# Relative attention on eight cores: position scores made and moved in half blocks of 64 queries, 576 columns wide, in place of blocks of 128 queries, 640 wide

**Profile.** How to read it: one execution, slowest core, us unless ns; L and a number is a source line. 1 busy time by engine, 2 the same in 40 slices (tenths; PEclk the granted TensorE clock), 3 DMA queues, 4 the chain that set the end, 5 groups by cost and what they waited for, 6 DMA issues and landing times. The chain is left out here.

```text
span 3045.7 us, 49708 instructions; the slowest of 8 cores (3005.8 to 3045.7 us)
## 1 busy us (share of the span) xinstructions
PE 2191.1 (72%) x17330; PEld 1272.0 (42%) x17330; DVE 2104.2 (69%) x3203; ACT 1783.5 (59%) x3536; POOL 1378.2 (45%) x837
## 2 busy tenths in 40 slices
PE   3678888887888875555555555568698898898955
PEld 1344444443444423333333333336355565555623
DVE  1466677666777742999999999931567576675741
ACT  1677788776777754555555555523466565565622
POOL 4345354544444122777777777710224233242320
PEclk7799999999999987999999999978799898998977
DMA  1999999999999901102011010020322223222100
GB/s 50 289 307 312 295 314 323 313 295 283 311 309 314 312 3 25 21 4 32 2 14 23 1 22 1 1 67 4 91 65 70 70 54 84 65 66 72 44 6 18
DMA packets 191108, 377.42 MB, mean 124 GB/s; under 512 B 19718, under 2 KB 38028, under 8 KB 188940
## 3 DMA queue, kind: packets, MB, share of 16 engines
q1 hardware_dynamic: 123276, 206.46, 24.8%
q10 hardware_dynamic: 67584, 167.78, 17.1%
HBM read 161.84 MB, written 168.03 MB: 108 GB/s over the span
## 5 line engine op out<-in xcount | busy, mean ns | idle before, releaser
L673 POOL TENSOR_TENSOR l1a_prob<-l1a_ex,l1a_rec 128x1024 f32<-128x1024 f32 x256 | 605.7, 2366 | 207.8 <-ACT l1a_rec L641 207.8
L611 DVE TENSOR_REDUCE l1a_total<-l1a_ex 128x128 f32<-128x1024 f32 x256 | 567.3, 2230 | 1.3 <-ACT l1a_ex L633 1.3
L1061 DVE CUSTOM_DVE_ANT_0 l0a_s<-l0a_cps_psum,l0a_rel 128x512 f32<-128x512 f32 x512 | 350.6, 685 | 307.3 <-PE l0a_cps_psum L929 163.7
L1026 ACT ACTIVATE l0a_pc<-l0a_pps_psum 128x640 f32<-128x640 f32 x512 | 357.9, 699 | 153.1 <-PE l0a_pps_psum L919 152.5
L633 ACT ACTIVATE l1a_ex<-l1a_s_psum 128x1024 f32<-128x1024 f32 x256 | 262.1, 1024 | 309.1 <-PE l1a_s_psum L567 309.1
L1019 ACT ACTIVATE l0a_ex<-l0a_s,l0a_ntop 128x512 f32<-128x512 f32 x512 | 365.8, 715 | 81.8 <-DVE l0a_ntop L1061 79.3
L567 PE MATMUL l1a_s_psum<-l1a_top,l1a_minus 128*128 128x512 bf16 x512 | 156.9, 389 | 353.4 <-DVE l1a_top L604 353.3
L604 DVE TENSOR_REDUCE l1a_top<-l1a_s_psum 128x128 bf16<-128x1024 f32 x256 | 378.5, 1479 | 25.9 <-PE l1a_s_psum L560 25.9
L1068 DVE COPY l0a_et<-l0a_tps_psum 128x512 f32<-128x512 f32 x512 | 353.1, 690 | 41.0 <-PE l0a_tps_psum L937 38.9
L937 PE MATMUL l0a_tps_psum<-model_ident,l0a_ex 128*128 128x128 f32 x2048 | 320.0, 281 | 2.9 <-DVE l0a_et L1068 1.9
L864 POOL TENSOR_SCALAR l0a_high<-l0a_x,l0a_marks 128x512 f16<-128x512 f32 x96 | 150.0, 1563 | 344.2 <-ACT l0a_x L993 344.2
(11 more groups left out here) (340 smaller groups left out, 4380.1 us busy)
## 6 DMA issues: line engine op xcount, KB each, us to landing
scratch<-l0a_pc ACTq DMA_DIRECT2D x128, 1280.0 KB, 10.0
l0a_rel<-scratch SPq DMA_DIRECT2D x128, 1024.0 KB, 10.1
l2fa_swappedk<-l2fa_rawk SPq DMA_DIRECT2D x192, 64.0 KB, 2.0
l2fa_swappedq<-l2fa_rawq SPq DMA_DIRECT2D x192, 64.0 KB, 2.0
l2f_wqkv<-in_L_ffn_Wqkv SPq DMA_DIRECT2D x6, 1536.0 KB
l2f_vev<-l2fa_v SPq DMA_DIRECT2D x48, 128.0 KB, 2.3
l1f_w<-in_L_ffn_w SPq DMA_DIRECT2D x16, 256.0 KB, 5.8
l2f_wo<-in_L_ffn_Wo SPq DMA_DIRECT2D x6, 512.0 KB
```

The costliest lines, as they stand in the source:

```text
L611: nc.vector.tensor_reduce(total[n % EXS][:], ex[n % EXS][:].rearrange("p b q -> p q b"), AX.X, ALU.add).then_inc(total_ready, 1)
L673: nc.gpsimd.tensor_tensor(prob[n % PROBS][:], ex[n % EXS][:], rec[n % EXS][:].rearrange("p (b q) -> p b q", b=1).broadcast_to([P, B, P]), ...
L1026: nc.scalar.activation(pc[g % KEPT][:, t, :], p_ps[:, first_col:first_col + WIN], ACT.Copy).then_inc(pc_ready, 1)
L1061: nc.vector.tensor_tensor_reduce(s[t][:], c_ps[t % 2][:], rel[g % RINGS][:, t, :], 1.0, 3.0e38, ALU.add, ALU.min, ntop[:, g % 2, t:t + 1]) ...
```

**Old kernel.**

| | us |
|---|---|
| median of 3 runs | 3042.47 |
| lowest and highest run | 3042.13, 3049.78 |
| profiled execution, span of its slowest core | 3045.7 |
| span of the other cores | 3005.8 to 3041.1 |
| first attention, about | 80 to 1070 |

**Reference program.**

```python
def _relative_shift(x):
    b, h, s, _ = x.shape
    x = jnp.pad(x, ((0, 0), (0, 0), (0, 0), (1, 0)))
    x = x.reshape(b, h, s + 1, s)
    return x[:, :, 1:, :].reshape(b, h, s, s)
...
pos = _sinusoid_pos_emb(S, D) @ Wp + bp
pos = pos.reshape(S, H, P).transpose(1, 0, 2)
content_score = jnp.einsum('bhsp,bhtp->bhst', q + u, k)
pos_score = jnp.einsum('bhsp,htp->bhst', q + v, pos)
pos_score = _relative_shift(pos_score)
score = (content_score + pos_score) / jnp.sqrt(jnp.float32(P))
weights = jax.nn.softmax(score, axis=-1)
out = jnp.einsum('bhst,bhtp->bhsp', weights, val)
```

**Modification.**

`HALF` is 64 and the window is 576 columns wide. The position columns of a block are made by TensorE in two halves of 64 queries, each over its own 576 columns, into the upper and the lower 64 partitions of the same PSUM place; a half's matmuls are cut where the next query's columns begin and at the end of the PSUM bank. The copy and the write to the scratch are the same instructions over 576 columns. A head is read back by two transfers, each of 64 partitions with all four blocks, and the waits count both.

```diff
--- before.py
+++ after.py
@@ -710,7 +710,8 @@
 AHEAD = 5
 RINGS = 3
 KEPT = 3
-WIN = S + P
+HALF = P // 2
+WIN = S + HALF
 EXS = 3
 OWNS = 3
 
@@ -837,7 +838,8 @@
         out_done = [sem(f"out_done{u}") for u in range(AHEAD)]
         rel_ready = [sem(f"rel_ready{u}") for u in range(RINGS)]
         rows = [scratch[u].rearrange("(t p c) -> p t c", p=P, c=WIN) for u in range(AHEAD)]
-        slanted = [bass.AP(scratch[u].tensor, P - 1, [[WIN - 1, P], [P * WIN, TB], [1, S]]) for u in range(AHEAD)]
+        slanted = [[bass.AP(scratch[u].tensor, HALF - 1 + r * HALF * WIN, [[WIN - 1, HALF], [P * WIN, TB], [1, S]]) for r in range(2)]
+                   for u in range(AHEAD)]
         sums_of = lambda u: vals[u][:].rearrange("p t (h c) -> p t h c", c=VC)
         at = lambda b: slice(b * S, (b + 1) * S)
         head_of = lambda g: (g // H, (g % H) // MEMBERS, g % MEMBERS)
@@ -898,13 +900,14 @@
                     sp.wait_ge(out_done[g % AHEAD], 16 * (g // AHEAD + 1))
                     if g >= RINGS:
                         sp.wait_ge(s_ready, TB * (g - RINGS + 1))
-                    sp.dma_start(rel[g % RINGS][:], slanted[g % AHEAD]).then_inc(rel_ready[g % RINGS], 16)
+                    for r in range(2):
+                        sp.dma_start(rel[g % RINGS][r * HALF:(r + 1) * HALF, :, :], slanted[g % AHEAD][r]).then_inc(rel_ready[g % RINGS], 16)
 
                 sp.wait_ge(zeroed, KEPT + GROUPS + 2)
                 for g in range(HEADS):
                     read(g)
                 for u in range(RINGS):
-                    sp.wait_ge(rel_ready[u], 16 * ((HEADS - u + RINGS - 1) // RINGS))
+                    sp.wait_ge(rel_ready[u], 2 * 16 * ((HEADS - u + RINGS - 1) // RINGS))
 
             @block.tensor
             def _(pe):
@@ -914,10 +917,18 @@
                         pe.wait_ge(split_ready, operand_at["qv", b, j] + 1)
                     if TB * g + t >= 1:
                         pe.wait_ge(pc_ready, TB * g + t)
-                    own = P * (t + 1)
-                    nc.tensor.matmul(p_ps[:, S - own:S], qv[j][:, t * P:(t + 1) * P], pos[g % H][:, 2 + S - own:2 + S], start=True, stop=True)
-                    nc.tensor.matmul(p_ps[:, S:S + WIN - own], qv[j][:, t * P + 1:(t + 1) * P + 1], pos[g % H][:, 1:1 + WIN - own],
-                                     start=True, stop=True).then_inc(p_ready, 1)
+
+                    split_col = S - P * (t + 1)
+                    for r in range(2):
+                        i0, rows = t * P + r * HALF, slice(r * HALF, (r + 1) * HALF)
+                        own, later = i0 + HALF, P * (t + 1)
+                        nc.tensor.matmul(p_ps[rows, split_col:split_col + own], qv[j][:, i0:i0 + HALF], pos[g % H][:, 2 + S - own:2 + S],
+                                         start=True, stop=True)
+                        for lo, hi in ((own, later), (later, WIN)):
+                            if lo < hi:
+                                done = nc.tensor.matmul(p_ps[rows, split_col + lo:split_col + hi], qv[j][:, i0 + 1:i0 + HALF + 1],
+                                                        pos[g % H][:, 1 + lo - own:1 + hi - own], start=True, stop=True)
+                    done.then_inc(p_ready, 1)
 
                 def content(g, t):
                     b, j, _ = head_of(g)
@@ -1028,7 +1039,7 @@
                 def write(g):
                     act.wait_ge(pc_ready, TB * (g + 1))
                     if g >= AHEAD:
-                        act.wait_ge(rel_ready[(g - AHEAD) % RINGS], 16 * ((g - AHEAD) // RINGS + 1))
+                        act.wait_ge(rel_ready[(g - AHEAD) % RINGS], 2 * 16 * ((g - AHEAD) // RINGS + 1))
                     act.dma_start(rows[g % AHEAD], pc[g % KEPT][:]).then_inc(out_done[g % AHEAD], 16)
 
                 act.wait_ge(zeroed, KEPT + GROUPS + 2)
@@ -1055,7 +1066,7 @@
                 def score(g, t):
                     dve.wait_ge(c_ready, TB * g + t + 1)
                     if t == 0:
-                        dve.wait_ge(rel_ready[g % RINGS], 16 * (g // RINGS + 1))
+                        dve.wait_ge(rel_ready[g % RINGS], 2 * 16 * (g // RINGS + 1))
                     if g >= 1:
                         dve.wait_ge(ex_ready, TB * (g - 1) + t + 1)
                     nc.vector.tensor_tensor_reduce(s[t][:], c_ps[t % 2][:], rel[g % RINGS][:, t, :], 1.0, 3.0e38, ALU.add, ALU.min,
```

**Predicted.** The prediction took the full DMA engines to bound the first attention, the rest of the kernel untouched. From 3042 us it took 44 for narrower rows and added 8 for TensorE's work and hand-over: 3006 us, range 2978 to 3046.

**After the run.** Run time went up by 0.67%.

| | before | after |
|---|---|---|
| median, us | 3049.79 (14 runs) | 3069.94 (14 runs) |
| lowest and highest run, us | 3042.13, 3122.74 | 3052.07, 3112.11 |
| profiled execution, slowest core, us | 3045.7 | 3052.3 |
| spans of the other cores in it, us | 3005.8 to 3041.1 | 3015.6 to 3045.7 |

The ratio is 1.0067 (95% interval 1.0037 to 1.0096): the kernel became slower by 0.7%, about 20 us, where 3006 us was forecast. The median of before is higher here than in the table ahead of the prediction because more runs have been added. The ratio leaves out runs in which one half of the chip was disturbed.

A forecast was written before the change was run, and what follows sets the result against it.

The forecast's parts named there:

- the cost of the reads: First attention, reading heads back: same bytes, only twice the issues, a read packet staying at 107 ns, so no cost.
- the 8 allowed for them: First attention, TensorE's added position columns and longer hand-over to the copy: some 8 us added to the total.
- the 44: First attention, scratch transfers: the 44 us subtracted in the sum for narrower written rows, from a range of 36 to 51.
- The bound: First attention: 16 full DMA engines set the pace, 7.69 us a head, 1.92 us a block; compute engines wait.
- The saving: First attention, writes to scratch: 64 of 640 columns fewer free 0.28 to 0.40 us a head, 36 to 51 us over 128 heads.
- The added products: First attention, TensorE: 512 more columns a block cost 0.225 us less 0.07 overlap, and should fit its 0.33 us idle.
- The rival: First attention: TensorE's idle time can't be filled, or reads into 64 partitions run slower; near 3085 us; slower had chance 0.16.

**Why the prediction was wrong.**

Forecast were 3006 us, 1.2% under the kernel before; measured was a ratio of 1.0067, 3069.94 us against 3049.79.

**The main cause: reading each head into two halves of 64 partitions took back what the narrower rows had saved.** The step that failed is the cost of the reads. The forecast held that they keep their bytes, that only the number of their issues doubles, and so that a read packet goes on taking 107 ns; it put the reads at nothing. Bytes and issues are as it said, and the issues are indeed free: with the old kernel's read cut into two transfers that each go to all 128 partitions, the ratio was 0.9998 (0.9971 to 1.0025). But each half read writes into half of the partitions, and its packets took 125 ns. The narrow rows alone, with the old products and one read of 128 partitions, took 0.9880 of before (0.9809 to 0.9951); with the half reads added they took 0.9987 (0.9961 to 1.0014), so the saving was gone; with the added products on top, which is the change, 1.0067 (1.0037 to 1.0096).

Three pairs of kernels that differ in the shape of the read alone give its price: 0.8% with the old rows and products (1.0081, 1.0042 to 1.0120), 1.5% in the change (1.0067 against 0.9913), 1.1% with narrow rows and the old products (0.9987 against 0.9880, with 0.8% either way). Each ratio is against the kernel before on the same chip; the kernels did not all run on one chip. With the read made whole the change gains, 0.9913 (0.9883 to 0.9943); with the products undone in its place it only comes out even. Of the 64 us between 3006 and 3070, the half reads make about 33 (0.9880 to 0.9987), the products 16 more than the 8 allowed for them, and the saving was 7 short of the 44; the other 8 are the median of before, 3042 us when the forecast was made and 3050 now.

The traces show it where only reads are in flight. First the kernel before at 601 to 604 us, then the kernel after at 632 to 636 us, both in the DMA view (packets, MB, share of 16 engines):

```profile
DMA packets 356, 0.71 MB, mean 238 GB/s; under 512 B 14, under 2 KB 14, under 8 KB 355
...
q1 hardware_dynamic: 355, 0.70, 92.0%
```

```profile
DMA packets 455, 0.89 MB, mean 222 GB/s; under 512 B 29, under 2 KB 29, under 8 KB 454
...
q1 hardware_dynamic: 454, 0.87, 99.6%
```

Into 128 partitions 238 GB/s moved while the engines were 92% busy, which would be 259 GB/s for full ones, and a packet took 0.920 x 3 us x 16 / 355 = 124 ns. Into 64 partitions 222 GB/s was all that full engines gave, and a packet took 0.996 x 4 x 16 / 454 = 140 ns. Single stretches scatter widely, so here are all of them: every 1 us of the 8 cores, 200 to 1000 us, in which read packets took at least 90% of the engines and write packets under 0.5%. Kernels that read into 128 partitions moved 254 to 277 GB/s in these on average (the middle four fifths in the kernel before lie between 170 and 344), and their median packet took 84 ns; the three that read into 64 moved 219 to 223 GB/s, with a median of 149 to 151 ns. Sixteen engines at 150 ns a packet of 2048 B make 218 GB/s. The Trainium skill, in "SBUF — State Buffer", section "Door 1: The DMA port swizzle", says that the first 64 partitions are reached through only 8 of the 16 ports of SBUF, with an asymptote of about 218 GB/s; the 219 to 223 GB/s here agree. The Trainium skill also says, in "DMA: Bandwidth & Descriptors", section "Rules for kernel authors", that two transfers to disjoint halves of the partitions serialize; that two half reads together moved no more than 223 GB/s fits that. The ports themselves show in no trace here. What halving the partitions cost in this mix is far less than half: on average a packet of such stretches took 151 to 154 ns in place of 119 to 129.

**The bound: right, but not all of it.** It was said that full DMA engines pace the first attention, 1.92 us a block on the slowest core. They were at 98.8% before and at 101.5% after (means over cores; the share is a sum of packet times, so it can pass 100%). Taking load off them did shorten the time (0.988 with the narrow rows alone). But undoing the added products shortened it too (1.0067 to 0.9987) with the engines as full, at 102%, so TensorE's work was part of the pace.

**The saving: right in size, by two misses that cancel in part.** Forecast were 0.28 to 0.40 us of the DMA engines a head and 36 to 51 us in all, from write packets that would take 112 to 115 ns in place of 124 and reads that would stay at 107. With the narrow rows alone, the engines' time (share times us a block, over all cores) fell from 1.863 to 1.760 us a block, 0.41 us a head, and the kernel took 0.988 of before (0.981 to 0.995), about 37 us less. But its write packets took 104 ns, and its read packets 112: the writes gained more than was said and the reads lost some. In the change the half reads took this back and more: 1.924 us of the engines a block, which is 0.16 more than with one read (1.762). The row pitch does not explain that, since both kernels have it.

**The added products: rightly sized as work, mis-sized as time.** Forecast were 0.225 us of TensorE a block less 0.07 of overlap, an amount that no row of the trace before supports, and 8 us of the total (0.3%). TensorE's busy time grew from 1.578 to 1.732 us a block, by 0.154. In the changed kernel they cost 0.8%, some 24 us: the step from 0.9987 (0.9961 to 1.0014), measured with the old products, to 1.0067 (1.0037 to 1.0096). This is the second cause of the loss. With one whole read it is the step from 0.988 to 0.991, 0.3%, which the interval of the first does not tell from nothing, and alone with wide rows 1.0018 (0.9995 to 1.0040). Here is where the extra time sits on TensorE, from the timelines of one block, after and then before (start us, us):

```profile
607.77 0.38 PE L940 MATMUL l0a_cps_psum<-l0a_own_k,l0a_qu 128*128 128x512 f16 x1
608.08 0.41 PE L925 MATMUL l0a_pps_psum<-l0a_pos,l0a_qv 128*64 128x448 f16 x2
608.29 0.23 PE L929 MATMUL l0a_pps_psum<-l0a_pos,l0a_qv 128*64 128x64 f16 x3
608.45 0.65 PE L948 MATMUL l0a_tps_psum<-model_ident,l0a_ex 128*128 128x128 f32 x4
```

```profile
606.50 0.38 PE L929 MATMUL l0a_cps_psum<-l0a_own_k,l0a_qu 128*128 128x512 f16 x1
606.72 0.38 PE L918 MATMUL l0a_pps_psum<-l0a_pos,l0a_qv 128*128 128x512 f16 x1
606.93 0.22 PE L919 MATMUL l0a_pps_psum<-l0a_pos,l0a_qv 128*128 128x128 f16 x1
606.99 0.60 PE L937 MATMUL l0a_tps_psum<-model_ident,l0a_ex 128*128 128x128 f32 x4
```

From the first position product to the first transpose it is 0.37 us after and 0.27 before: 512 more columns for 0.10 us, so the halves overlap by more than the 0.07 us I took off. Some 1700 blocks of the 8 cores, 200 to 1000 us, bear this out, with means of 0.38 and 0.28 us. The position products also begin 0.31 us after the content product in place of 0.22, behind a matmul of the same shape, so it is 0.19 us more in this block. That second part shows only where nothing has to be waited for (medians 0.32 and 0.22 us); in many blocks a wait covers it.

**The waits moved as the shares say.** Who waited for whom, 200 to 1000 us, in the kernel after:

```profile
ACT l0a_pc L1037 <- PE l0a_pps_psum L929: 141.5, 115, 3.2
...
DVE l0a_s L1072 <- PE l0a_cps_psum L940: 121.5, 133, 2.9
...
DVE l0a_s L1072 <- DMA l0a_rel<-scratch: 21.1, 9, 3.6
```

Before, on its slowest core, the same three waits were

```profile
ACT l0a_pc L1026 <- PE l0a_pps_psum L919: 121.5, 120, 3.0
...
DVE l0a_s L1061 <- DMA l0a_rel<-scratch: 109.0, 40, 8.0
DVE l0a_s L1061 <- PE l0a_cps_psum L929: 95.7, 99, 3.0
```

On these two cores VectorE's wait for the read rows fell by 88 us, its wait for TensorE's content scores rose by 26, and ScalarE's for the position columns by 20. The slowest cores overstate it: over the 8 cores the means went from 81 to 37, from 107 to 117 and from 119 to 137 us. Had I looked at the waits of the changed kernel alone, I would have called TensorE the bound; but with one whole read in place of the two halves and the same products, the wait for the read rows fell further, to 12 us, and the kernel gained 1.5%. So both the transfers and TensorE cost time here.

Whether the products cost more beside half reads than without is not shown. The times point that way (0.8% against 0.2 to 0.3%), but the first has an interval of 0.4 to 1.2%, the 0.3% one of 0.8% either way, and the kernels ran on different chips. The blocks counted in one profiled execution of each kernel do not: there the products added 0.026 us a block beside half reads, 0.032 beside one read of narrow rows and 0.038 with wide rows, all within what chips and single executions differ by.

**The rival was named, but its price does not follow and it was held unlikely.** The forecast's strongest way to the other side had both causes in it, reads into 64 partitions that run slower and a hand-over of TensorE that can't be filled, either of which would end near 3085 us; a slower kernel had a chance of 0.16. Half of 0.225 us in each of 512 blocks is 58 us, which makes 3056 us on the forecast's shortened transfers or 3100 on the old pace, not 3085, and the slower reads had no sum at all. Measured, the step to half reads with narrow rows (0.9880 to 0.9987) is 33 us and the products are some 24 us more; against a saving of 37 us they gave 3070 us.

**What to carry to other kernels.**

Where transfers set the pace, ask of each transfer not only its bytes and its count but which partitions it covers: a read of 1 MB into 128 partitions cut in two by partitions cost 0.8% to 1.5% of the whole kernel; cut in two along the free dimension (the blocks, within each partition) it cost nothing that was measured (0.9998). A change that saves bytes on one queue can lose them on another, so write the sum in time of the DMA engines for both queues: here 0.10 us a block saved and 0.16 lost. And an engine's idle time is not free because another engine is full: with TensorE idle for a sixth of the time, 0.15 us more of its work in a block cost 0.8% of the kernel, with the DMA engines full before and after.

**What the runs showed of the hardware.**

Where reads alone kept the 16 DMA engines full, they moved 254 to 277 GB/s into 128 partitions and 219 to 223 GB/s into 64, with the same 2048 B packets: the median packet took 84 ns in the first case and about 150 ns in the second. Over all of 200 to 1000 us, with writes in flight much of the time, a read packet of the slowest core took 121 ns against 104 to 108 with rows written 640 columns wide, and 124 to 125 against 112 with rows of 576.

A full share of the DMA engines is no measure of the work done. Over the 8 cores it was 101.5% at 294 GB/s with the half reads and 95.5% at 302 GB/s with one whole read of the same bytes.

Matmuls of 64 stationary columns, those into one half of PSUM's partitions after those into the other, overlapped: the 1152 columns of a block took 0.37 us from the first product to the first transpose behind them, where 640 columns with 128 stationary ones took 0.27 us. At 0.44 ns a column, 1152 one after another would be 0.51 us (an estimate from the matmuls before). But where nothing was waited for, the first of them began 0.31 us after the start of the content product, a matmul of 128 stationary columns and 512 moving ones, and one of 128 stationary columns 0.22 us after it.
